# A decoder layer on one core: routing weights turned inside the next group's scores, softmax sums gathered in two ways, ticks and one projection reordered

### Which function is being tuned?

```python
# cross attention
scores = jnp.where(causal, qh @ kh.T / sqrt(16), finfo.min)
attn = jax.nn.softmax(scores, axis=-1)
out = (attn @ vh).reshape(b, sq, H) @ Wout.T
# experts
probs = jax.nn.softmax(x @ router_w.T)
top_w, top_i = jax.lax.top_k(probs, 2)
top_w = top_w / top_w.sum(-1, keepdims=True)
combine = (one_hot(top_i, E) * top_w[..., None]).sum(1)      # the routing weights
h = silu(x @ w_gate[e]) * (x @ w_up[e])
routed = einsum('eth,te->th', h @ w_down[e], combine)
out = routed + sigmoid(x @ shared_gate_w) * shared
```

### Which lines change?

In the first group the sums of the softmax weights no longer stand beside the values: each matmul pair now has a second pair with `onesp` in place of the values, and DVE reads values and sums from the bank and writes the normalised result. Groups two to four keep the sums beside the values. The ticks of `n4` and `y0` are 1 and 2 instead of 2 and 1, and on DVE the last sequence's normalisation (`normalised(3)`) comes behind the first tick of `y0`. `zero_edge` is called before the ticks of `x3c` instead of behind them. The transposes of the routing weights go from the end of a group to between the second and third score of the next one, and two score banks change places. `project(g + 1, 0)` goes ahead of the tick of `r2`, and `mixed_input(g + 1, 1)` ahead of that of `r1`. In the first group two weight splits on DVE go from `x2a` to `r2`, the turning of the next input goes behind both `attend` calls, `input_differences(1)` behind `attended(3)`, the idle products there go, and the output projection waits for all four sequences.

```diff
         selc = sb("selc", [P, XH], BF16)
+        onesp = sb("onesp", [P, 2, 2 * XD], F32)
         decay = sb("decay", [P, H, P], F32)
...
         xm = A[:, R2 + 1032:R2 + 3080].rearrange("p (s n) -> p s n", s=4)
-        cwT = A[0:E + 1, R2 + 3080:R2 + 3080 + GT]
+        cwT = A[0:E + 1, R2 + 3584:R2 + 3584 + GT]
         att = A[:, R2:R2 + 4096].rearrange("p (s n) -> p s n", s=8)
...
-        def sums_of(g, b):
-            return hb[:, 0, :] if g == 0 and b % 2 else rec
         SWAP = list(range(XD, 2 * XD)) + list(range(XD))
+        def attend_released(g, b):
+            return (o_taken, (g - 1) * 4 + b) if g else (yT_ready, b)
...
         W_EARLY = 4
-        SCORE_BANKS = [0, 1, 2, 3, 5, 6, 7]
+        SCORE_BANKS = [0, 1, 2, 3, 5, 7, 6]
...
         POINTS = ["n0", "n1", "n2", "n3", "n4", "n5"] + [f"x{b}{p}" for b in range(GB) for p in "abc"] + ["y0", "r0", "r1", "r2", "r3"]
-        COUNT = dict(n0=1, n1=2, n2=2, n3=2, n4=2, n5=1, y0=1, r0=2, r1=1, r2=1, r3=1)
+        COUNT = dict(n0=1, n1=2, n2=2, n3=2, n4=1, n5=1, y0=2, r0=2, r1=1, r2=1, r3=1)
         for b in range(GB):
...
         HIGH_AT = dict(n1=(3, 4), n2=(5, 6, 7))
-        LOW_AT = dict(n5=(1, 2, 3), x0a=(0, 4, 5), x2a=(6, 7))
+        LOW_AT = dict(n5=(1, 2, 3), x0a=(0, 4, 5), r2=(6, 7))
         LOW_POOL_AT = dict(n5=(3,), x1c=(4,), x3c=(5, 6))
...
                                     pattern=[[-1, P]], channel_multiplier=1))
+            made(pool.memset(onesp[:], 0.0))
+            for w in range(2):
+                made(pool.memset(onesp[:, w, XD * w:XD * w + XD], 1.0))
             for n in range(E):
...
                     other = slice(XD, 2 * XD) if w == 0 else slice(0, XD)
-                    pool.memset(xvp.rearrange("p b (h w) n -> p (b h) w n", w=2)[:, :, w, other], 1.0).then_inc(xvp_ones, 1)
+                    pool.memset(xvp.rearrange("p b (h w) n -> p (b h) w n", w=2)[:, :, w, other], 1.0 if g else 0.0).then_inc(xvp_rest, 1)
                 if g == 0:
-                    pool.wait_ge(xvp_ones, 2)
+                    pool.wait_ge(xvp_rest, 2)
                 point(g, "n1")
...
                         layer_rstd(0, g + 1)
+                    if b == GB - 1 and g + 1 < NG:
+                        zero_edge(g + 1)
                     point(g, f"x{b}c")
-                if g + 1 < NG:
-                    zero_edge(g + 1)
                 point(g, "y0")
...
                     act.wait_ge(o_part, g * 4 + b + 1)
-                    if g and b:
+                    if b:
                         act.wait_ge(yT_ready, g * 4 + b)
-                    elif g == 0 and b >= 2:
-                        act.wait_ge(yT_ready, b - 1)
-                    src = PS[attend_bank(g, b)][:, 0:2 * P]
-                    act.activation(sums_of(g, b), src, ACT.Copy, scale=xcol[:, 1:2]).then_inc(o_copied, 1)
+                    src = PS[4][:, 0:2 * P]
+                    act.activation(rec, src, ACT.Copy, scale=xcol[:, 1:2]).then_inc(o_copied, 1)
                     act.activation(yT[:, :, b * T:(b + 1) * T], src.rearrange("p (m t) -> p m t", m=KC), ACT.Copy, scale=xcol[:, 0:1]).then_inc(o_copied, 1)
...
                         point(g, f"x{b}b")
-                        first_heads(b)
-                        if b == 2:
-                            mixed_input(1)
-                        first_heads(b + 1)
                 else:
...
+                if g == 0:
+                    mixed_input(1)
                 point(g, "y0")
...
                     if n == 0 and g:
-                        pe.wait_ge(o_taken, g * 4)
+                        pe.wait_ge(*attend_released(g - 1, GB))
                     elif n == 3 or n == 4:
...
+            def turn_routing(g):
+                pe.wait_ge(cw_ready, g + 1)
+                for b in range(GB):
+                    last = nc.tensor.transpose(PS[cw_bank(g)][0:E + 1, b * T:(b + 1) * T], cw[:, b, :], ident[:])
+                last.then_inc(cw_turned, 1)
             pe.wait_ge(ident_made, 1)
...
                         n = 4 * u + i
+                        if n == 2 and g:
+                            turn_routing(g - 1)
                         if n >= 7:
...
                             pe.wait_ge(gu_used, (g - 1) * FN)
-                        elif n == 5 and g:
+                        elif n == 5 and g >= 2:
+                            pe.wait_ge(x3_ready, (g - 1) * 2)
+                        elif n == 6 and g:
                             pe.wait_ge(cwT_ready, g)
-                        elif n == 6 and g >= 2:
-                            pe.wait_ge(x3_ready, (g - 1) * 2)
                         rows = slice(32 * i, 32 * i + 32)
...
                             if i == 0:
-                                pe.wait_ge(o_taken, g * 4 + b - 1)
+                                pe.wait_ge(*attend_released(g, b - 1))
                         elif g == 0 and b == 1 and i == 0:
...
                     if b and g:
-                        pe.wait_ge(o_taken, g * 4 + b)
+                        pe.wait_ge(*attend_released(g, b))
+                    if g:
+                        for m in range(2):
+                            for w in range(2):
+                                for i in range(4):
+                                    a = (2 * w + m) * T
+                                    last = mm(PS[4][32 * i:32 * i + 32, a:a + T], xvp[:, b, 8 * m + 2 * i + w, :],
+                                              pex[:, i, (2 * m + w) * T:(2 * m + w + 1) * T], start=True, stop=True, skip_group_check=True)
+                        last.then_inc(o_part, 1)
+                        return
                     for m in range(2):
-                        for w in range(2):
-                            for i in range(4):
-                                a = (2 * w + m) * T
-                                last = mm(PS[attend_bank(g, b)][32 * i:32 * i + 32, a:a + T], xvp[:, b, 8 * m + 2 * i + w, :],
-                                          weights_of(g, b)[:, i, (2 * m + w) * T:(2 * m + w + 1) * T], start=True, stop=True, skip_group_check=True)
+                        for s in range(2):
+                            for w in range(2):
+                                for i in range(4):
+                                    v = xvp[:, b, 8 * m + 2 * i + w, :] if s == 0 else onesp[:, w, :]
+                                    a = (2 * s + m) * T
+                                    last = mm(PS[attend_bank(g, b)][32 * i:32 * i + 32, a:a + T], v, weights_of(g, b)[:, i, (2 * m + w) * T:(2 * m + w + 1) * T],
+                                              start=w == 0, stop=w == 1, skip_group_check=True)
                     last.then_inc(o_part, 1)
...
                         attend(b)
-                        if b == 2:
-                            turn_norm(0, 1, tokx, 2)
-                        idle_product(10 - 2 * b, 1)
                         attend(b + 1)
...
+                if g == 0:
+                    turn_norm(0, 1, tokx, 2)
                 point(g, "y0")
-                if g == 0:
-                    pe.wait_ge(o_taken, 3)
-                out_projection(yT, [(yT_ready, g * 4 + 2), (yT_ready, g * 4 + 2)], wX[:, 1], (0, 1), wout_ready)
+                halves = 2 if g else 4
+                out_projection(yT, [(yT_ready, g * 4 + halves), (yT_ready, g * 4 + halves)], wX[:, 1], (0, 1), wout_ready)
                 point(g, "r0")
...
                     down(g - 1, n - 2)
+                if g + 1 < NG:
+                    project(g + 1, 0)
                 point(g, "r2")
                 if g + 1 < NG:
-                    project(g + 1, 0)
                     point(g, "r3")
...
                         gate_up(g, n)
-                pe.wait_ge(cw_ready, g + 1)
-                for b in range(GB):
-                    last = nc.tensor.transpose(PS[cw_bank(g)][0:E + 1, b * T:(b + 1) * T], cw[:, b, :], ident[:])
-                last.then_inc(cw_turned, 1)
+                if g == NG - 1:
+                    turn_routing(g)
                 if g == 0:
...
                         dve.wait_ge(*((decay_low, H // 2) if u == 0 else (decay_high, 2)))
-                    if u == 1 and i == 2 and g:
+                    if u == 1 and i == 3 and g:
                         dve.wait_ge(cw_out, 16 * g)
...
+                def attended(b):
+                    dve.wait_ge(o_part, g * 4 + b + 1)
+                    if b:
+                        dve.wait_ge(yT_ready, g * 4 + b)
+                    nc.vector.reciprocal(rec, PS[attend_bank(g, b)][:, 2 * P:4 * P]).then_inc(rec_ready, 1)
+                    dve.wait_ge(rec_ready, g * 4 + b + 1)
+                    tt(yT[:, :, b * T:(b + 1) * T], PS[attend_bank(g, b)][:, 0:2 * P].rearrange("p (m t) -> p m t", m=KC),
+                       rec.rearrange("p (m t) -> p m t", m=KC), ALU.mult).then_inc(yT_ready, 1)
                 def second_heads(b):
```

(51 more changed lines are left out.)

### What did one profiled run look like?

The page is one execution under the profiler, slowest core; times in us unless marked ns, Lnnn a source line. Parts: engine busy times, 40 slices in busy tenths (PEclk is TensorE's granted clock), DMA queues, the critical chain, the costliest instruction groups (busy, mean ns, idle before and its releaser), DMA issues.

```text
span 668.8 us, 15291 instructions
## 1 busy us (share of the span) xinstructions
PE 615.7 (92%) x6184; PEld 486.1 (73%) x6184; DVE 409.9 (61%) x856; ACT 280.6 (42%) x640; POOL 338.4 (51%) x453
## 2 busy tenths in 40 slices
PE   7987978499999999799999999899999999999996
PEld 6444446354888889654797888764697889889996
DVE  6797789759643555778763555768863365652220
ACT  4956234042335655242324655233323666343332
POOL 6673155014355666324364765333364666518766
PEclk9989987699999999899999999899999999999999
DMA  8921000002031121002021111002011111104220
GB/s 191 355 61 33 1 1 2 0 1 65 26 84 28 39 62 42 14 16 66 11 84 42 38 56 41 21 16 65 10 48 35 43 44 60 22 27 132 69 70 17
DMA packets 41824, 34.08 MB, mean 51 GB/s; under 512 B 9901, under 2 KB 41206, under 8 KB 41754
## 3 DMA queue, kind: packets, MB, share of 16 engines
q1 hardware_dynamic: 39850, 31.27, 16.9%
q10 hardware_dynamic: 1904, 1.84, 0.8%
HBM read 30.92 MB, written 2.17 MB: 49 GB/s over the span
## 4 chain that ended last, share of the span: by engine, by line
PE 33%; DVE 25%; POOL 17%; ACT 11%; issue 11%; DMA 2%; ACTq 0%; POOLq 0%; DVEq 0%
PE bank L1014 6%; DVE A L1494 6%; DVE nm L1571 5%; POOL hb L616 5%; POOL A L691 3%; POOL hT_last L700 3%; POOL hT L605 3%; PE bank L1196 3%; PE bank L1123 2%; ACT A L881 2%; ACT L795 2%; PE bank L1112 2%; PE bank L1011 2%; PE bank L1213 2%; DVE hb L1469 2%
## 5 line engine op out<-in xcount | busy, mean ns | idle before, releaser
L605 POOL TENSOR_TENSOR hT<-hb,hT 128x256 fp32r<-128x256 f32 (+1 forms) x102 | 78.4, 769 | 75.6 <-ACT hT L764 75.6
L616 POOL TENSOR_TENSOR hb<-hb,cwb 128x256 f32<-128x256 f32 (+1 forms) x102 | 76.4, 749 | 75.5 <-DVE hb L1469 75.4
L1469 DVE TENSOR_TENSOR hb<-hb,bank 128x256 f32<-128x256 f32 (+1 forms) x102 | 42.7, 419 | 115.3 <-ACT hb L774 115.3
L764 ACT ACTIVATE hT<-hb 128x256 fp32r<-128x256 f32 (+1 forms) x102 | 42.4, 416 | 128.5 <-POOL hb L616 128.5
L1018 PE MATMUL bank<-xTf,wGh 128*128 128x256 f32 x272 | 83.4, 307 | 0.0
L1494 DVE TENSOR_TENSOR A<-bank,decay 128x512 f32<-128x512 f32 x128 | 77.5, 681 | 8.4 <-PE bank L1112 8.4
L1019 PE MATMUL bank<-xTf,wGh 128*128 128x256 f32 x272 | 76.7, 282 | 0.0
L1020 PE MATMUL bank<-xTf,wGl 128*128 128x256 f32 x272 | 76.6, 282 | 0.0
L1019 PE MATMUL bank<-xTf,wUh 128*128 128x256 f32 x256 | 72.2, 282 | 0.0
L1018 PE MATMUL bank<-xTf,wUh 128*128 128x256 f32 x256 | 72.1, 282 | 0.0
L1020 PE MATMUL bank<-xTf,wUl 128*128 128x256 f32 x256 | 72.1, 281 | 0.0
(11 more groups left out here) (217 smaller groups left out, 1436.2 us busy)
## 6 DMA issues: line engine op xcount, KB each, us to landing
cwb<-cw_rows SPq DMA_DIRECT2D x54, 128.0 KB, 3.0
A<-cw_rows SPq DMA_DIRECT2D x18, 128.0 KB, 3.2
A<-in_x SPq DMA_DIRECT2D x4, 512.0 KB, 4.2
res<-in_x SPq DMA_DIRECT2D x4, 512.0 KB, 4.3
out_x<-res SPq DMA_DIRECT2D x8, 256.0 KB, 2.4
rawG<-in_L_ffn_w_gate SPq DMA_DIRECT2D x2, 704.0 KB, 6.2
rawU<-in_L_ffn_w_up SPq DMA_DIRECT2D x2, 704.0 KB, 6.8
cwb<-cw_rows SPq DMA_DIRECT2D x12, 112.0 KB, 2.5
```

Source lines behind the costliest of these rows:

```text
L605: pool.tensor_tensor(hT[hr, c % 2, 1, :], hb[hr, c % 2, :], hT[hr, c % 2, 0, :].bitcast(F32), ALU.subtract).then_inc(h_lo, 1)
L616: pool.tensor_tensor(hb[hr, c % 2, :], hb[hr, c % 2, :], cwb[hr, c % CWS, :], ALU.mult).then_inc(h_scaled, 1)
L764: act.activation(hT[hidden(n), c % 2, 0, :], hb[hidden(n), c % 2, :], ACT.Copy).then_inc(h_hi, 1)
L1469: tt(h, h, up_part(PS[5 + c % 2], n), ALU.mult).then_inc(gu_used, 1)
```

### How fast was the old version?

| | before |
|---|---|
| time, median of 3 runs | 668.2 us (667.42 to 668.63) |
| the profiled execution's own time | 670.88 us |
| its span | 668.8 us |
| PE busy | 615.7 us, 92% |
| DVE busy | 409.9 us, 61% |
| POOL busy | 338.4 us, 51% |
| ACT busy | 280.6 us, 42% |
| mean granted TensorE clock | 0.977 |
| chain that ended last | PE 33%, DVE 25%, POOL 17%, ACT 11%, issue 11% |
| groups' first scores begin at | 31, 148, 302 and 456 us; the experts of the fourth group run alone from about 600 us |

### Faster or slower?

The kernel now needs 2.5% less time.

| | before | after |
|---|---|---|
| time, median of 5 runs each | 668.63 us (667.42 to 670.36) | 651.4 us (651.1 to 657.27) |
| ratio after to before | | 0.9754, 95% interval 0.9709 to 0.98 |
| profiled execution, its span | | 657.27 us, 655.5 us |
| PE busy | | 611.3 us, 93% |
| DVE busy | | 411.9 us, 63% |

The change made the kernel 17.2 us faster; 11 us had been forecast. The profiled execution of after is the slowest of its five, so a second profile of the same kernel is used beside it, taken in the first experiment.

A forecast was written before the change was run, and what follows sets the result against it. PE was taken to bound groups two to four (92% busy), DVE to pace the first. Gains of 7 + 1 + 2 + 2 = 12 us, cut to 11, gave 657 us, range 651 to 663.

The forecast's parts named there:

- The second tick at the end of the cross attention: End of cross attention, groups two to four: fills PE's wait of 2.95 us; 7 us for groups two and three, 1 fourth.
- The clock: Second half of the output projection, second group: 3.68 us at half speed after PE's wait, against 1.89 us for the first.
- That the LayerNorm's turning, robbed of the tick beside it, would be uncovered: At n4, without its tick: LayerNorm chain uncovered, 2.25 us per group, returning y0's gain; about 671 us; slower 0.06.
- both halves of the first group's output projection run at half speed: First group, part of the case for slower: 3.8 us more, about 671 us in all; slower 0.06.
- The next group's projection put ahead of the last down products: Wait for the down product near 282 to 284 us: the projection fills most of it, in two groups, 2 us.
- The first group: DVE sets the pace and loses two scalar_tensor_tensors and a shuffle per sequence and 2.15 us of weight splitting: 2 us gained.
- The later maxima: First group: counted against its gain, with no size of its own; the first group's net was 2 us gained.
- Both halves of the projection behind the last sequence: First group's output projection: counted against its gain, with no size of its own; net 2 us gained.
- The doubled matmuls: First group's attend matmuls: counted against its gain, with no size of its own; net 2 us gained.
- The routing transposes: They move off the group's seam into the scores, where DVE's weighing sets the pace: nothing either way.
- the deduction of 1 us for what would reappear elsewhere: Whole kernel: the summed gain of 12 us cut to 11 us for what reappears elsewhere.

The follow-up runs named there:

- the first experiment: The changed kernel run once more with no edit: 650.95 us (650.01 to 653.87), ratio to before 0.9741.

### Why was the prediction right, and where its terms were off?

The forecast was 657 us with a range of 651 to 663, faster; measured were 651.4 us against 668.6 us. That is 0.4 us inside the lower end of the range: 17.2 us gained where 11 us had been forecast. The main cause is that PE, the engine that bounds groups two to four, no longer stands idle ahead of the second half of the cross attention's output projection, nor runs that half at the lower clock: in the second group the wait went from 2.95 to 0.21 us and the eight matmuls from 3.68 to 1.99 us. Those groups went from 153.7 and 153.8 us to 148.2 us, which is 11 of the 17.2 us; the first group brought about 5 us and the fourth 1.3 us.

- **The second tick at the end of the cross attention, forecast 3.5 us in each of two groups and 1 us in the fourth.** The mechanism was right: a block of expert work moved there covers PE's wait for DVE's normalisation. With the tick alone put back (and DVE's order with it) the groups took 1.8, 1.8 and 1.3 us more, with a wait of 2.02 us and the clock still high. With the sooner zeroing of the edge, a column of zeros that DVE waits for, put back as well, they took 4.3 and 2.7 us more than in the changed kernel; with the edge alone put back, 0.9 us more. So with the edge late, as in the kernel before, the tick is worth 3.5 us where the clock falls, as forecast, and 1.8 us where it does not, and the edge brings 0.9 us on top. The forecast did not count the edge as a part of its own. In the fourth group PE's wait of 0.99 us ahead of that half is gone.
- **The clock.** The second halves after a wait of 2.95 us ran at half speed, nearly to their end, in both groups of the kernel before (3.68 and 3.57 us where 1.99 us is full speed); after 2.94 us one of two did so for a part of its length (2.84 us) in the kernel with edge and tick put back; after the waits of up to 2.03 us at this place none did. The granted clock was 0.50 between 273.5 and 275.5 us of the kernel before, in the midst of such a half, and 1.00 ahead of it. In the mixed case it was 1.00 from 268.6 to 269.5 us and 0.50 from 270.5 to 272.5 us, and the experts' matmuls behind it start 0.21 us apart instead of 0.12 us. The Trainium skill, "TensorE: Matmul & The Clock Gate", section "What's actually happening", states that in the traces it was measured from, the granted rate was either half or full and never between. These traces agree: the stretches above read 0.50 or 1.00.
- **That the LayerNorm's turning, robbed of the tick beside it, would be uncovered (the way in which it could have become slower, 671 us).** It did not happen: no wait ahead of that turning is among PE's waits after. Nor did both halves of the first group's output projection run at half speed; all 16 matmuls took 3.72 us. The 671 us do not come out of their own terms either: 657 us with the 8 us of the tick given back and 3.8 us more in the first group are about 669 us.
- **The next group's projection put ahead of the last down products, forecast 1 us in each of two groups.** Right in kind, too small: with it alone put back both groups took 1.5 us more, and a wait of 1.20 us for GpSimd's low part was there again.
- **The first group, forecast 2 us.** This term was mis-sized most. With the first group's cross attention alone put back the kernel took 657.3 us against 651.0 us, and two traces that reach that stage within 0.02 us of each other leave it 4.5 us apart. I had named DVE as its pace rightly, and that it loses two operations and a shuffle per sequence and 2.15 us of weight splitting. I then took too much off. The later maxima cost 0.9 us. Both halves of the projection behind the last sequence cost nothing, since all 16 matmuls took 3.72 us at full speed where the last eight alone had taken 3.78 us after a wait of 4.87 us. And I had left out that the input differences (three operations of 0.68 us) went behind the last normalisation, off this chain, and that the second sequence's normalisation left it too, to a place ahead of the maxima. The doubled matmuls did cost: DVE now waits 3.56 us for them.
- **The routing transposes, forecast to bring nothing.** The scores start no sooner, since they wait for ACT's gate values (at the third group's start PE waited 0.16 us for ACT behind the transposes, and waits 0.78 us without them), and DVE's weighing has a gap of 0.30 us behind its second operation. That part seems to cost about 0.3 us per seam; it is read from the trace and was not tried alone.
- **The sum.** 7 + 1 + 2 + 2 less 1 made 11 us. Measured: 11 us in groups two and three together (forecast for them 9), 1.3 us in the fourth (1), about 5 us in the first (2). Each of them came out above its forecast, so the deduction of 1 us for what would reappear elsewhere was not needed; what did reappear, such as the 0.3 us of the routing, was smaller than what had been missed.

By traces the parts of groups two and three add up so, in each: tick 1.8, edge 0.9, projection 1.5, the higher clock about 1.7 (which either the tick or the edge brings), less some 0.3 for the routing, 5.6 against 5.4 and 5.6 measured.

### What carries over to other kernels?

Where one engine is nearly always busy, look for the one or two places per round in which it is not, and move filling work there from a place where it had no gap to fill. Count the matmuls behind the gap as well: here they could take nearly twice their time, so that a gap of 2.95 us cost up to 4.6 us, and in one group a shortening of it by 0.9 us alone brought that extra back. Two parts that shorten the same gap do not add up: the one that comes first takes the clock's share too. In a stage that a slower engine paces, it paid to double the matmuls to spare that engine's shuffles; price every operation that leaves its chain, those that only move behind it too.

### What did the runs show of the hardware?

- A wait of 2.94 us let the granted clock fall in one group and not in the next (0.83 and 1.00 over the 10 us around it), in the same kernel, with the same wait and the same matmuls around it. Such a term is to be put into a sum as a range, here 0 to 1.7 us.
- The first stretch of one and the same kernel took 147.4 and 144.0 us in two profiles, while the groups that keep PE busy repeat to 0.1 us. By subtraction from the spans it was 141.8 to 148.6 us in four runs of the kernel with the tick put back. Differences of single microseconds are therefore read from the groups of a trace and not from the medians alone: for the tick the medians say 8.1 us and the groups 4.9 us.
